# A four-layer graph network on one Trainium2 core: row counts taken from transposed tiles, sorted packs moved among the layers, contiguous segments

## The chip, the cores and the metric

One core of one Trainium2 chip runs the whole kernel in one launch. The metric is the device time of that launch in microseconds. The profile's engines are PE (matrix), DVE (vector), ACT (scalar), POOL (GpSimd) and SP (DMA issue).

## What is computed

`x` is 2048 x 128, `adj` is 2048 x 2048, non-negative and sparse, with the heaviest rows at the top. Four layers follow each other, each with a residual and a layer norm `LN` over 128 features:

```python
x = LN(x + relu(adj @ (x @ k) + b))
d = rsqrt(adj.sum(1) + 1e-6)
x = LN(x + (d[:, None] * (adj + I) * d) @ (x @ w))
x = LN(x + x @ W_self + (adj @ x / clip(adj.sum(1), 1)) @ W_neigh)
m = gelu((x @ msg_w[:, :D].T)[:, None] + (x @ msg_w[:, D:].T)[None] + msg_b)
agg = einsum('ijd,ij->id', m, adj)
h = gelu(concat([x, agg]) @ upd_w.T + upd_b) + x
x = LN(x + LN(h) * ln_w + ln_b)
```

## The kernel before, in words

**Layers 1 to 3.** SP loads the transposed `adj` in 16 tiles of 1 MB, which stay in SBUF. DVE adds them up as they land (L838) for the row sums. PE multiplies (L1012) in chunks of 512 rows, c = 0 to 3; ACT copies each product out (`copy_Y`, L539), PE projects it (`project`), and DVE's `norms(l, ...)` adds the residual and normalises. `s_zfree` tells PE that DVE has read a projection.

**Order of rows.** The fourth layer gives its first 64 rows in full (`dense`: PE broadcasts a row of `adj`, ACT takes 2 x 1024 gelus, DVE multiplies and sums, L923). The other rows go by lists of neighbours, in tiles of 128 rows sorted by their number of non-zeros, so that tile t needs only `SLOTS[t]` slots. Tile 0 is rows 64 to 127, each split over two partitions. For the sort, SP loads `adj` once more in 15 row tiles, ACT counts non-zeros by a sum of signs (`count_signs`, L530), DVE makes a key per row (L877), PE broadcasts the keys (`broadcast_keys`), and DVE and ACT count how many keys lie above each (L883, L600), which is the rank. POOL scatters row numbers by rank to DRAM (L451), SP reads them back, DVE makes `perm` (L894), and `load_rows(t)` on POOL gathers the rows of tile t (L432) into one of two buffers.

**Pack.** `pack(t)` on DVE turns 128 gathered rows into `SLOTS[t]` pairs of weight and column. It splits the row into `SEGS[t]` segments, takes eight maxima of each (L788) and their positions (L791), joins the 8 x SEGS candidates to keys and sorts them in rounds of eight (L808, L812). Segment g is the elements g, g+nseg, g+2 nseg and so on: `src[:, g::nseg]`.

**Message loop.** It walks over groups of 4 slots, 73 in all; POOL gathers one row of `table` per slot and partition (L489) into a ring of eight groups; DVE adds the source term (L936), ACT takes the gelu (L666) and makes diagonals of weights (L683), PE sums. Each engine's order is written out by hand with fixed lags. At the end of tile t DVE runs `pack(FIRST_LATE + t)`, and POOL after the gathers of tile t issues `load_rows(t + 5)`. Four updates (L947 on) end groups of tiles. `take_rows` on POOL and `cast_parts` on ACT split the 64 dense rows into three bf16 parts, in four pieces, each a DMA and five steps that alternate between the two engines (L414 to L418, L550 to L554). If any row overflows its slots or segment, a flag runs all rows in full after the loop.

## Time and profile before

| | us |
|---|---|
| median of 3 runs (705.6 to 709.1) | 707.67 |
| the profiled execution | 707.02 |
| its span, first to last instruction | 705.2 |
| busy PE, DVE, ACT, POOL | 414.9, 538.2, 352.6, 352.5 |
| granted TensorE clock, mean | 0.817 |

The span is what the trace shows; 1.8 us of this execution lie around it. A row of the timeline has its start and its length in microseconds; in brackets stand the idle time ahead of it and what ended that.

### The profile page before, as it was taken

What the parts mean: (1) busy time and instruction counts of PE and PEld (TensorE: products, weight loads), DVE (VectorE), ACT (ScalarE), POOL (GpSimd) and SP (SyncE); (2) the same over time, 40 slices, a digit from 0 to 9 for tenths busy, and PEclk for the clock granted to TensorE, in tenths of its full rate; (3) what the DMA queues carried; (4) which work ended last, traced back from release to release, by engine and by line L of the source; (5) the groups of instructions that cost most, each with busy time, mean ns of one, the idle gap of its engine ahead of it and who ended that gap; (6) DMA issues with size and microseconds to landing.
All of it is one profiled execution on the core that took longest, in us unless ns stands there. A gap on an engine that the chain in (4) does not pass through costs nothing.

```text
span 705.2 us, 6415 instructions
## 1 busy us (share of the span) xinstructions
PE 414.9 (59%) x1566; PEld 232.0 (33%) x1582; DVE 538.2 (76%) x1613; ACT 352.6 (50%) x636; POOL 352.5 (50%) x400
## 2 busy tenths in 40 slices
PE   6999878979995889725544352723326433334440
PEld 2445435445443644412322231312113212222230
DVE  3873518964998495688668989898799999899843
ACT  0007654730230239937955764943658543756660
POOL 4010003255320037777777777777717766777321
PEclk9999998989997979977976957767587667677975
DMA  9996882003311025441382323332313333222100
GB/s 343 411 416 207 292 298 60 0 5 94 93 63 61 20 78 158 110 117 53 51 117 53 115 53 116 116 115 57 108 23 100 113 110 110 67 60 60 38 16 16
DMA packets 30210, 79.22 MB, mean 112 GB/s; under 512 B 8533, under 2 KB 18378, under 8 KB 24282
## 3 DMA queue, kind: packets, MB, share of 16 engines
q0 software_dynamic: 13456, 39.53, 20.8%
q1 hardware_dynamic: 15408, 38.73, 15.1%
q10 hardware_dynamic: 1306, 0.53, 0.3%
q8 instruction: 13, 0.21, 0.1%
q14 instruction: 27, 0.22, 0.1%
HBM read 73.33 MB, written 5.37 MB: 112 GB/s over the span
## 4 chain that ended last, share of the span: by engine, by line
DVE 37%; ACT 15%; POOL 14%; issue 13%; PE 11%; DMA 8%; POOLq 0%; DVEq 0%; SPq 0%; ACTq 0%
POOL adjT_sb L489 10%; PE ps L1012 10%; DVE cpos L791 9%; DVE cand L788 8%; ACT adjT_sb L660 7%; DVE adjT_sb L923 4%; DMA pack_in<-in_adj 4%; ACT adjT_sb L683 4%; DVE hid L883 3%; DVE keys L808 2%; POOL rows_by_rank L451 2%; DVE pairs L812 2%; ACT signs L530 1%; ACT adjT_sb L666 1%; DMA adjT_sb<-msg_dst_rows,jslot 1%
## 5 line engine op out<-in xcount | busy, mean ns | idle before, releaser
L489 POOL DMA_INDIRECT adjT_sb<-msg_dst_rows,jslot x269 | 261.1, 971 | 124.1 <-issue 78.0
L1012 PE MATMUL psB<-parts,sel_bf 128*128 128x512 bf16 x240 | 91.6, 475 | 204.8 <-DVE adjT_sb L923 200.9
L923 DVE SCALAR_TENSOR_TENSOR adjT_sb<-adjT_sb,psB 128x1024 f32<-128x1024 f32 x128 | 151.1, 1218 | 34.7 <-ACT adjT_sb L660 34.4
L660 ACT ACTIVATE adjT_sb<-adjT_sb 128x1024 f32<-128x1024 f32 x128 | 140.5, 1140 | 61.3 <-DVE adjT_sb L923 61.2
L1012 PE MATMUL ps<-adjT_sb,X 128*128 128x512 f32 x256 | 115.6, 608 | 6.7 <-DMA adjT_sb<-in_adjT 6.6
L1012 PEld LDWEIGHTS psB<-parts,sel_bf 128*128 128x128 bf16 x256 | 18.5, 106 | 253.2 <-DVE adjT_sb L923 248.2
L1012 PE MATMUL ps<-adjT_sb 128*128 128x128 f32 (+1 forms) x538 | 85.6, 310 | 25.0 <-ACT adjT_sb L666 24.9
L1012 PEld LDWEIGHTS ps<-adjT_sb 128*128 128x128 f32 x538 | 84.7, 227 | 42.3 <-issue 31.1
L791 DVE FIND_INDEX8 cpos<-cand,pack_in 128x8 uint32<-128x64 f32 (+3 forms) x160 | 76.0, 500 | 0.0
L683 ACT ACTIVATE adjT_sb<-ident,wslot 128x128 f32<-128x128 f32 x233 | 74.3, 389 | 0.0
L788 DVE MAX8 cand<-pack_in 128x8 f32<-128x64 f32 (+3 forms) x160 | 67.3, 496 | 6.5 <-DMA pack_in<-in_adj,perm 6.3
L1012 PEld LDWEIGHTS ps<-adjT_sb,X 128*128 128x128 f32 x256 | 49.2, 196 | 65.1 <-issue 64.6
L666 ACT ACTIVATE adjT_sb<-adjT_sb 128x512 f32<-128x512 f32 (+2 forms) x73 | 42.6, 586 | 45.9 <-DVE adjT_sb L936 45.9
L936 DVE TENSOR_TENSOR adjT_sb<-adjT_sb 128x512 f32<-128x512 f32 (+2 forms) x73 | 46.9, 647 | 17.9 <-DMA adjT_sb<-msg_dst_rows,jslot 16.4
L1012 PE MATMUL ps<-adjT_sb,U 128*128 128x512 f32 x128 | 57.8, 604 | 0.0
L416 POOL TENSOR_TENSOR xs<-xs,parts 128x1024 f32<-128x1024 f32 x4 | 8.5, 2123 | 74.9 <-ACT parts L550 74.9
L530 ACT ACTIVATE signs<-pack_in 128x2048 bf16<-128x2048 f32 (+1 forms) x16 | 29.7, 1856 | 17.1 <-DMA pack_in<-in_adj 16.6
L838 DVE TENSOR_TENSOR parts<-parts,adjT_sb 128x2048 f32<-128x2048 f32 x14 | 32.1, 2292 | 6.0 <-DMA adjT_sb<-in_adjT 6.0
L543 ACT ACTIVATE root<-mv,eps_ln 128x4 f32<-128x4 f32 x20 | 5.8, 292 | 60.2 <-DVE mv L741 60.2
L1012 PEld LDWEIGHTS ps<-adjT_sb,U 128*128 128x128 f32 x128 | 24.2, 195 | 26.6 <-issue 26.6
L432 POOL DMA_INDIRECT pack_in<-in_adj,perm x15 | 14.5, 965 | 36.4 <-DVE cpos L791 29.0
L445 POOL DMA_INDIRECT out<-adjT_sb,perm x15 | 15.3, 1021 | 32.2 <-DVE adjT_sb L750 28.3
(138 smaller groups left out, 502.3 us busy)
## 6 DMA issues: line engine op xcount, KB each, us to landing
adjT_sb<-in_adjT SPq DMA_DIRECT2D x16, 1024.0 KB, 8.1
pack_in<-in_adj SPq DMA_DIRECT2D x15, 1024.0 KB, 4.9
adjT_sb<-msg_dst_rows,jslot POOLq DMA_INDIRECT x269, 2.6
xs<-in_adj POOLq DMA_DIRECT2D x16, 128.0 KB, 3.5
node_rows<-adjT_sb SPq DMA_DIRECT2D x4, 512.0 KB, 3.1
msg_dst_rows<-adjT_sb SPq DMA_DIRECT2D x4, 256.0 KB, 2.3
node_rows<-X SPq DMA_DIRECT2D x4, 256.0 KB, 3.6
X<-in_x SPq DMA_DIRECT2D x1, 768.0 KB, 7.3
```

The lines of the kernel that those rows point to most:

```text
L489: pl.indirect_dma_start(edge[:, g % RING, k, :], None, table, by_row(jslot[:, FIRST[g] + k:FIRST[g] + k + 1])).then_inc(s_gath[g % RING], 16)
L530: act.activation(signs[:, 0:w], pack_in[:, t % 2, 0:w], ACT.Sign, accum_out=plus[:, t:t + 1]).then_inc(s_plus, 1)
L660: act.activation(gel[:, h, :], dT[:, h * HW:(h + 1) * HW], ACT.Gelu, bias=sT[:, bass.ds(col, 1)] if not isinstance(col, int) else sT[:, co ...
L666: act.activation(e, e, ACT.Gelu).then_inc(s_edge, 1)
L683: ins = act.activation(diag[:, g % RING, k, 0:w], (ident if t else sel_f)[:, 0:w], ACT.Copy, scale=wslot[:, f + k:f + k + 1])
L788: ins = nc.vector.max(cand[:, 8 * g:8 * g + 8], src[:, g::nseg])
L791: ins = nc.vector.max_index(cpos[:, 8 * g:8 * g + 8], cand[:, 8 * g:8 * g + 8], src[:, g::nseg])
L838: ins = nc.vector.tensor_tensor(acc_rows, adjT_sb[:, 0, :] if J == 1 else acc_rows, adjT_sb[:, J, :], ALU.add)
L883: link(nc.vector.tensor_scalar(rank_junk[:, 0:KW[0]], psB[0][:, 0:KW[0]], keycol[:, k:k + 1], 0.0, ALU.is_gt, ALU.add, accum_out=above[:, ...
L923: nc.vector.scalar_tensor_tensor(out=junk[:, h, :], in0=gel[:, h, :], scalar=1.0, in1=psB[h][:, :], op0=ALU.mult, op1=ALU.mult, accum_out= ...
L936: nc.vector.tensor_tensor(e, e, (sxu[:, q % XR, 0:D] if t else SV).unsqueeze(1).to_broadcast([P, n, D]), ALU.add).then_inc(s_pair, 1)
L1012: return nc.tensor.matmul(out_, l, r, start=start, stop=stop)
```

## The change

The signs are taken by ACT from each transposed tile as it lands (bf16), DVE adds the 16 sign tiles up, PE turns the sum into counts by row (`count_columns`) and broadcasts them (`broadcast_counts`), and DVE makes the keys between the chunks of the first layer's `norms`; the second load of `adj` goes away. The ranks follow that `norms` (7 columns on DVE, 8 on ACT). `pack(1)` now stands ahead of the second layer's `norms`, `pack(2)` and `pack(3)` ahead of the third's, `pack(4)` behind it. All four pieces of `take_rows` come behind `load_rows(3)`. Segments are contiguous, over a second copy of `adj` with its columns dealt out anew by the host (`adjS`); the table is stored in the same order, by 16 DMAs in place of 4. Tile 0 has 30 slots in place of 36.

```diff
-SLOTS = [36, 42, 25, 21, 18, 16, 15, 14, 13, 12, 12, 11, 10, 9, 8, 7]
-SEGS = [16, 32, 16, 16, 16] + [8] * 5 + [4] * 6
-MAXC = 8 * max(SEGS)
+SLOTS = [30, 42, 25, 21, 18, 16, 15, 14, 13, 12, 12, 11, 10, 9, 8, 7]
+SEGS = [8, 16, 16, 16, 8, 8, 16, 8, 8, 8] + [4] * 6
+MAXS = max(SEGS)
+SB = 16
+SEGW = N // MAXS
+MAXC = 8 * MAXS
...
-FIRST_LATE = 4
-KEYS_AFTER = 5
+FIRST_LATE = 5
+RA = 8
 NS = T - 1
 
-KW = [HW, NS * P - HW]
...
+        key_bc = pack_in[:, 0, :]
+        row_ids = pack_in[:, 1, :].bitcast(I32)
...
-        rank_junk = hid[:, :, :, :].rearrange("p a t d -> p (a t d)")
+        rank_junk = hid[:, :, :, :].rearrange("p a t d -> p (a t d)").bitcast(BF16)
+        sign_in = [pack_in[:, 0, :].bitcast(BF16)[:, 0:N], pack_in[:, 0, :].bitcast(BF16)[:, N:2 * N],
+                   XT2.bitcast(BF16)[:, 0:N], XT2.bitcast(BF16)[:, N:2 * N]]
...
-            for t in range(1, T):
-                if t >= 3:
-                    sp.wait_ge(s_plus, t - 2)
-                sp.dma_start(pack_in[:, t % 2, :], adj[t * P:(t + 1) * P, :]).then_inc(s_nat[t % 2], 16)
-            sp.wait_ge(s_plus, T - 2)
-            sp.dma_start(pack_in[:, 0, 0:N // QV], adjV).then_inc(s_vin, 16)
+            sp.wait_ge(s_kb, H)
+            sp.dma_start(pack_in[:, 1, 0:N // QV], adjV).then_inc(s_vin, 16)
 
             sp.wait_ge(s_order, 16 * NS)
...
             tiles = lambda tab: tab.rearrange("(t p) d -> p t d", p=P)
+            spots = table.rearrange("(r b a c) d -> r c a b d", r=TC, b=SB, c=NC)
             for c in range(NC):
                 sp.wait_ge(s_Dnc, c + 1)
-                sp.dma_start(tiles(table)[:, c * TC:(c + 1) * TC, :], Dn[:, c * TC:(c + 1) * TC, :]).then_inc(s_tab, 16)
+                for r in range(TC):
+                    sp.dma_start(spots[r, c], Dn[:, c * TC + r, :]).then_inc(s_tab, 16)
             for c in range(NC):
...
             def load_rows(t):
-                if t == 1:
-                    pl.wait_ge(s_plus, T - 1)
-                elif t == 2:
-                    pl.wait_ge(s_plus, T)
-                    pl.wait_ge(s_pfree, 1)
-                else:
+                if t > 1:
                     pl.wait_ge(s_pfree, t - 1)
-                pl.indirect_dma_start(pack_in[:, t % 2, :], None, adj, by_row(perm[:, t - 1:t])).then_inc(s_pin[t % 2], 16)
+                b = (t + 1) % 2
...
-            for k in range(2):
-                take_rows(k)
             pl.wait_ge(s_rank, 1)
             for k in range(NS):
                 pl.indirect_dma_start(order, by_row(rank_i[:, k:k + 1]), ids[:, k, :], None).then_inc(s_order, 16)
             pl.wait_ge(s_perm, 1)
-            for t in range(1, 3):
+            for t in range(1, 4):
                 load_rows(t)
-            for k in range(2, QG * H):
+            for k in range(QG * H):
                 take_rows(k)
-            for t in range(3, 5):
+            for t in range(4, 6):
                 load_rows(t)
...
-                if t + 5 < T:
-                    load_rows(t + 5)
+                if t + 6 < T:
+                    load_rows(t + 6)
...
+            for J in range(T):
+                act.wait_ge(s_adjT[J], 16)
+                if J >= 4:
+                    act.wait_ge(s_sgadd, max(J - 4, 1))
+                act.activation(sign_in[J % 4], adjT_sb[:, J, :], ACT.Sign).then_inc(s_sg, 1)
...
-            act.wait_ge(s_kb, 1)
-            for k in range(NS):
-                if k >= 2:
-                    act.wait_ge(s_arank, k - 1)
-                o = k % 2 * HW
-                act.activation(signs[:, o:o + KW[1]], psB[1][:, 0:KW[1]], ACT.Sign, bias=keycol[:, k:k + 1], scale=-1.0,
-                               accum_out=above[:, 1, k:k + 1]).then_inc(s_arank, 1)
+
+            act.wait_ge(s_kb, H)
+            for k in range(RA):
+                if k:
+                    act.wait_ge(s_arank, k)
+                act.activation(signs[:, 0:NS * P], key_bc[:, P:N], ACT.Sign, bias=keycol[:, k:k + 1], scale=-1.0,
+                               accum_out=above[:, k:k + 1]).then_inc(s_arank, 1)
...
-                if k + 2 < QG * H:
-                    cast_parts(k + 2)
+                for i in ((0, 1), (2,), (), (3,))[k]:
+                    cast_parts(i)
...
+                L = (N if t else N // QV) // nseg
+                by_seg = lambda v: v.rearrange("p (s k) -> p s k", k=8)
+                first = by_seg(seg_f[:, :])[:, 0:nseg * (L // SEGW):L // SEGW, :]
                 c, p, col = cand[:, 0:C], cpos[:, 0:C], cwork[:, 0:C]
-                src = pack_in[:, t % 2, 0:(N if t else N // QV)]
+                b = (t + 1) % 2
+                src = pack_in[:, b, 0:(N if t else N // QV)]
                 if t:
-                    dve.wait_ge(s_pin[t % 2], 16 * ((t + 1) // 2))
+                    dve.wait_ge(s_pin[b], 16 * ((t + 1) // 2))
                 else:
                     dve.wait_ge(s_vin, 16)
                 for g in range(nseg):
-                    ins = nc.vector.max(cand[:, 8 * g:8 * g + 8], src[:, g::nseg])
+                    ins = nc.vector.max(cand[:, 8 * g:8 * g + 8], src[:, g * L:(g + 1) * L])
                 link(ins)
                 for g in range(nseg):
-                    ins = nc.vector.max_index(cpos[:, 8 * g:8 * g + 8], cand[:, 8 * g:8 * g + 8], src[:, g::nseg])
+                    ins = nc.vector.max_index(cpos[:, 8 * g:8 * g + 8], cand[:, 8 * g:8 * g + 8], src[:, g * L:(g + 1) * L])
...
+            def add_signs(J):
+                dve.wait_ge(s_sg, J + 1)
+                if J > 1:
+                    dve.wait_ge(s_sgadd, J - 1)
+                nc.vector.tensor_tensor(signs[:, :], sign_in[0] if J == 1 else signs[:, :], sign_in[J % 4], ALU.add).then_inc(s_sgadd, 1)
 
             dve.wait_ge(s_adjT[0], 16)
             for J in range(1, T):
...
                 ins = nc.vector.tensor_tensor(acc_rows, adjT_sb[:, 0, :] if J == 1 else acc_rows, adjT_sb[:, J, :], ALU.add)
                 if J < T - 1:
                     link(ins)
+                if J > 2:
+                    add_signs(J - 2)
             ins.then_inc(s_accall, 1)
...
-            norms(0, relu_add, scaled=True)
-
-            dve.wait_ge(s_plus, T - 1)
-            nc.vector.scalar_tensor_tensor(out=keycol[:, :], in0=plus[:, 1:T], scalar=float(N), in1=rid[:, :],
-                                           op0=ALU.mult, op1=ALU.add).then_inc(s_key, 1)
+            def make_keys(c):
+                if c == 0:
+                    dve.wait_ge(s_cols, 1)
+                    nc.vector.tensor_copy(plus[P - GV:, 0:1], psS[1][P - GV:, T:T + 1])
+                    link(nc.vector.tensor_copy(plus[:, 1:T], psS[1][:, T + 1:2 * T]))
+                    nc.vector.scalar_tensor_tensor(out=keycol[:, :], in0=plus[:, 1:T], scalar=float(N), in1=rid[:, :],
+                                                   op0=ALU.mult, op1=ALU.add).then_inc(s_key, 1)
+                elif c <= H:
+                    h = c - 1
+                    dve.wait_ge(s_half, c)
+                    nc.vector.scalar_tensor_tensor(out=key_bc[:, h * HW:(h + 1) * HW], in0=psB[1][:, :], scalar=float(N),
+                                                   in1=row_ids[:, h * HW:(h + 1) * HW], op0=ALU.mult, op1=ALU.add).then_inc(s_kb, 1)
+
+            norms(0, relu_add, scaled=True, behind=make_keys)
+            dve.wait_ge(s_key, 1)
+            dve.wait_ge(s_kb, H)
+            for k in range(RA, NS):
+                link(nc.vector.tensor_scalar(rank_junk[:, 0:NS * P], key_bc[:, P:N], keycol[:, k:k + 1], 0.0,
+                                             ALU.is_gt, ALU.add, accum_out=above[:, k:k + 1]))
+            dve.wait_ge(s_arank, RA)
+            link(nc.vector.tensor_scalar(above[:, 0:RA], above[:, 0:RA], -0.5, 0.5 * (NS * P - 1), ALU.mult, ALU.add))
+            nc.vector.tensor_scalar(rank_i[:, :], above[:, :], 0.0, float(NS * P - 1), ALU.max, ALU.min).then_inc(s_rank, 1)
             pack(0)
-            dve.wait_ge(s_key, 1)
-            dve.wait_ge(s_kb, 1)
-            for k in range(NS):
-                link(nc.vector.tensor_scalar(rank_junk[:, 0:KW[0]], psB[0][:, 0:KW[0]], keycol[:, k:k + 1], 0.0,
-                                             ALU.is_gt, ALU.add, accum_out=above[:, 0, k:k + 1]))
-            dve.wait_ge(s_arank, NS)
-
-            nc.vector.tensor_scalar(rank_f[:, 0:HW // P], above[:, 1, 0:HW // P], -0.5, 0.5 * KW[1], ALU.mult, ALU.add)
-            link(nc.vector.tensor_scalar(rank_f[:, HW // P:], above[:, 1, HW // P:], -0.5, 0.5 * (KW[1] - 1), ALU.mult, ALU.add))
-            link(nc.vector.tensor_tensor(rank_f[:, :], rank_f[:, :], above[:, 0, :], ALU.add))
-            nc.vector.tensor_scalar(rank_i[:, :], rank_f[:, :], 0.0, float(NS * P - 1), ALU.max, ALU.min).then_inc(s_rank, 1)
-
-            norms(1, dis_add)
             dve.wait_ge(s_pld, 16)
             nc.vector.tensor_scalar(perm[:, :], ids[:, :, 0], 0.0, float(N - 1), ALU.max, ALU.min).then_inc(s_perm, 1)
             pack(1)
+
+            norms(1, dis_add)
             pack(2)
+            pack(3)
             norms(2, self_add)
-            pack(3)
+            pack(4)
...
-            def broadcast_keys():
-                pe.wait_ge(s_key, 1)
-                pe.wait_ge(s_zfree, NC)
-                for k in range(NS):
-                    h, i = divmod(k * P, HW)
-                    ins = mm(psB[h][:, i:i + P], keycol[:, k:k + 1].to_broadcast([P, P]), ident[:, :])
-                ins.then_inc(s_kb, 1)
+            def count_columns():
+                pe.wait_ge(s_sgadd, T - 1)
+                for t in range(T):
+                    ins = mm(psS[1][:, T + t:T + t + 1], signs[:, t * P:(t + 1) * P], ones_bf[:, 0:1])
+                ins.then_inc(s_cols, 1)
+
+            def broadcast_counts(h):
+                if h:
+                    pe.wait_ge(s_kb, h)
+                else:
+                    pe.wait_ge(s_key, 1)
+                    pe.wait_ge(s_rowsum, 1)
+                for q in range(HW // CW):
+                    o = h * HW + q * CW
+                    ins = mm(psS[q], ones_bf[:, :], signs[:, o:o + CW])
+                ins.then_inc(s_half, 1)
...
-                    if l == 1 and J == KEYS_AFTER:
-                        broadcast_keys()
...
-                if l == 1 and c == 0:
-                    pe.wait_ge(s_rank, 1)
...
-                    t = c * TC + i
-                    ins = mm(ps[2][:, i * D:(i + 1) * D], XT[:, t * P:(t + 1) * P], wts[:, MDST, :])
+                    ins = mm(ps[2][:, i * D:(i + 1) * D], XT[:, c * CW + i:(c + 1) * CW:TC], wts[:, MDST, :])
...
                     if l == 0 and c == 1:
                         row_sums()
+                        count_columns()
+                    if l == 0 and c >= 2:
+                        broadcast_counts(c - 2)
...
+    spot = np.arange(N)
+    r, b, a1, c = spot // CW, spot // (N // TC // SB) % SB, spot // NC % (P // SB), spot % NC
+    adjS = a["adj"][:, c * CW + (a1 * SB + b) * TC + r]
     arrays = {
...
+        "adjV": adjS[P - GV:P].reshape(GV, QV, N // QV).transpose(1, 0, 2).reshape(P, N // QV),
```

DVE's order from the start of the program, before (`parts` holds the running row sums):

```order
L838 TENSOR_TENSOR parts<-adjT_sb 128x2048
L838 TENSOR_TENSOR parts<-parts,adjT_sb 128x2048 x14
L848 SCALAR_TENSOR_TENSOR hid<-psB,X 128x512
L738 BN_STATS bn<-hid 128x6 x4
L741 BN_AGGR mv<-bn 128x2 x4
L748 RECIPROCAL rstd<-root 128x4
```

and of the change:

```order
L830 TENSOR_TENSOR parts<-parts,adjT_sb 128x2048 x2
L825 TENSOR_TENSOR signs<-pack_in 128x2048
L830 TENSOR_TENSOR parts<-parts,adjT_sb 128x2048
L825 TENSOR_TENSOR signs<-signs,U 128x2048
L830 TENSOR_TENSOR parts<-parts,adjT_sb 128x2048
```

From there a second add per tile follows each first one, 15 in all, two of them behind the last tile and ahead of the first `norms`.

DVE's order around the ranks, before (L883 is a rank column, L859 opens the second layer's `norms`):

```order
L831 TENSOR_SCALAR jslot<-cwork,quarter 128x36
L883 TENSOR_SCALAR hid,above<-psB,keycol 128x1024 x15
L887 TENSOR_SCALAR rank_f<-above 128x8
L888 TENSOR_SCALAR rank_f<-above 128x7
L889 TENSOR_TENSOR rank_f<-rank_f,above 128x15
L890 TENSOR_SCALAR rank_i<-rank_f 128x15
L859 SCALAR_TENSOR_TENSOR hid<-psB,dis,X 128x128 x4
```

and of the change, at the end of `pack(1)` (L855 opens the second layer's `norms`):

```order
L794 MAX keys<-pairs 128x8 x2
L802 SCALAR_TENSOR_TENSOR cjunk,twice<-keys 128x41
L805 TENSOR_SCALAR wbits<-keys 128x42
L807 TENSOR_SCALAR jtop<-keys 128x42
L809 SCALAR_TENSOR_TENSOR wslot<-keys,wbits 128x42
L814 TENSOR_SCALAR jslot<-jtop 128x42
L855 SCALAR_TENSOR_TENSOR hid<-psB,dis,X 128x128 x4
```

A whole pack, which waits for the gathered rows of tile 1, has moved in front of the second layer's `norms`; the ranks have moved further ahead of it.

ACT's order ahead of the third layer's first `copy_Y`, of the change (L553 copies a transposed chunk, L545 to L549 are one piece of `cast_parts`, L534 is `copy_Y`):

```order
L553 ACTIVATE U<-psB 128x512
L545 ACTIVATE parts<-xs 128x1024
L547 ACTIVATE parts<-xs 64x1024
L549 ACTIVATE parts<-xs 32x1024
L553 ACTIVATE U<-psB 128x512 x2
L545 ACTIVATE parts<-xs 128x1024
L547 ACTIVATE parts<-xs 64x1024
L549 ACTIVATE parts<-xs 32x1024
L534 ACTIVATE YT<-ps 128x512 x2
```

Four such pieces stand there where two stood before; the other two had been ahead of the ranks.

## Rows read from the trace of the kernel before

**Rows 1.** DVE timeline, 89 to 677 us: start, length, line, operation, idle before.

```profile
89.11 0.87 DVE L773 TENSOR_SCALAR U<-X,dis 128x128 f32<-128x128 f32 x4
...
108.25 0.18 DVE L877 SCALAR_TENSOR_TENSOR keycol<-plus,rid 128x15 f32<-128x15 f32 x1 [18.28 <-ACT signs L530]
...
123.47 1.99 DVE L831 TENSOR_SCALAR jslot<-cwork,quarter 128x36 uint32<-128x36 f32 x1
...
145.90 0.17 DVE L890 TENSOR_SCALAR rank_i<-rank_f 128x15 uint32<-128x15 f32 x1
...
176.24 5.54 DVE L788 MAX8 cand<-pack_in 128x8 f32<-128x64 f32 x32 [6.30 <-DMA pack_in<-in_adj,perm]
...
218.81 0.69 DVE L865 TENSOR_TENSOR U<-psB,X 128x512 f32<-128x512 f32 x1
...
223.82 0.69 DVE L865 TENSOR_TENSOR U<-psB,X 128x512 f32<-128x512 f32 x1
...
676.52 1.15 DVE L936 TENSOR_TENSOR adjT_sb<-adjT_sb 128x512 f32<-128x512 f32 x2
```

**Rows 2.** POOL timeline: first and last gather of the loop.

```profile
256.18 0.95 POOL L489 DMA_INDIRECT adjT_sb<-msg_dst_rows,jslot  x1 [42.38 <-DMA msg_dst_rows<-adjT_sb]
...
660.16 0.95 POOL L489 DMA_INDIRECT adjT_sb<-msg_dst_rows,jslot  x1 [0.30 <-issue]
```

**Rows 3.** ACT timeline: first cast of pieces three and four, third layer's first copy.

```profile
182.63 1.06 ACT L550 ACTIVATE parts<-xs 128x1024 bf16<-128x1024 f32 x1 [14.82 <-DMA xs<-in_adj]
...
195.23 1.06 ACT L550 ACTIVATE parts<-xs 128x1024 bf16<-128x1024 f32 x1 [4.33 <-DMA xs<-in_adj]
...
203.86 0.60 ACT L539 ACTIVATE YT<-ps 128x512 f32<-128x512 f32 x1
```

**Rows 4.** PE timeline: third layer, first projection, wait for DVE, last projection.

```profile
204.52 0.49 PE L1012 MATMUL psB<-wts,YT 128*128 128x128 f32 x2 [0.94 <-ACT YT L539]
...
223.84 1.11 PE L1086 MATMUL ps<-ident,X 128*128 128x128 f32 x4 [8.62 <-DVE X L750]
...
243.20 0.39 PE L1012 MATMUL psB<-wts,U 128*128 128x128 f32 x2
```

**Rows 5.** The chain in order of time: start us, us, what (first maxima of two packs).

```profile
364.78 4.19 DVE cand L788 x8
...
629.74 3.93 DVE cand L788 x4
```

**Rows 6.** Groups by line and form: count | busy us, mean ns | idle before.

```profile
L489 POOL DMA_INDIRECT adjT_sb<-msg_dst_rows,jslot x269 | 261.1, 971 | 124.1 <-issue 78.0 <-DMA msg_dst_rows<-adjT_sb 42.4 <-PE ps L1012 2.7
L923 DVE SCALAR_TENSOR_TENSOR adjT_sb<-adjT_sb,psB 128x1024 f32<-128x1024 f32 x128 | 151.1, 1218 | 34.7 <-ACT adjT_sb L660 34.4
...
L838 DVE TENSOR_TENSOR parts<-parts,adjT_sb 128x2048 f32<-128x2048 f32 x14 | 32.1, 2292 | 6.0 <-DMA adjT_sb<-in_adjT 6.0
...
L791 DVE FIND_INDEX8 cpos<-cand,pack_in 128x8 uint32<-128x512 f32 x24 | 24.7, 1048 | 0.0
L788 DVE MAX8 cand<-pack_in 128x8 f32<-128x512 f32 x24 | 24.3, 1080 | 0.0
...
L791 DVE FIND_INDEX8 cpos<-cand,pack_in 128x8 uint32<-128x256 f32 x40 | 23.5, 608 | 0.0
L788 DVE MAX8 cand<-pack_in 128x8 f32<-128x256 f32 x40 | 21.3, 603 | 0.0
L883 DVE TENSOR_SCALAR_CACHE_REDUCE hid<-psB,keycol 128x1024 f32<-128x1024 f32 x15 | 19.3, 1284 | 0.5
...
L808 DVE MAX8 keys<-pairs 128x8 f32<-128x128 f32 x30 | 7.3, 286 | 0.5
...
L812 DVE MATCH_REPLACE8 pairs<-keys,pairs 128x128 f32<-128x128 f32 x22 | 5.9, 276 | 0.0
...
L808 DVE MAX8 keys<-pairs 128x8 f32<-128x256 f32 x12 | 4.5, 418 | 0.2
...
L812 DVE MATCH_REPLACE8 pairs<-keys,pairs 128x256 f32<-128x256 f32 x10 | 4.0, 409 | 0.0
```

**Rows 7.** DMA issues: queue, count, KB each, median us to landing.

```profile
msg_dst_rows<-adjT_sb SPq DMA_DIRECT2D x4, 256.0 KB, 2.3
```

67 lines of the change are left out of this document (25 added, 42 removed).

## The prediction, made blind

> **What bounds the kernel now.** I read the page first (busy time and slices), then the timelines of DVE, ACT, POOL and PE for the layers, then the chain in order of time for the message loop, and the groups by form for prices. Two stretches matter.
>
> *The layers, 0 to 256 us.* The reader sees DVE idle for 18.3 us from the end of the first `norms` at 90.0 until the last signs are counted, then `pack(0)` until 125.5, then the ranks until 146.1 [rows 1]; PE stands still for the keys and again for the ranks. From there 30.2 us pass until the rows of tile 1 lie in SBUF, and DVE spends 176.2 to 218.8 on packs 1 and 2, while the third layer's product is already there: PE does its first projection at 204.5 [rows 1, 4]. The first gather of the loop goes out at 256.2 [rows 2].
>
> *The loop, 256 to the end.* A gather costs POOL 971 ns and 78.0 us of issue gaps over 256 intervals, 0.30 us each [rows 6]; over a whole tile I count 1.264 us per instruction, between 0.971 + 0.30 and a little less. Through tiles 0 and 1 (78 gathers and 2 others, 101.1 us, to 357.3) POOL is the bound, since `pack(5)` starts at 364.8, only 7.5 us after them [rows 5]. Behind that DVE is the bound: ten tiles end until `pack(15)` starts at 629.7 [rows 5], while POOL, with 303 instructions x 1.264 = 383 us of work in the 404.9 from its first gather to the end of its last, waits for 22 [rows 2]. During a pack ACT and PE stand nearly still.
>
> **The change, part by part.** Durations are from the profiled execution, 707.0 us with a span of 705.2; the median of the runs, 707.7, is 0.7 above it.
>
> *Signs and counts.* ACT's 16 signs fit under the loads (one tile per 2.7 us). DVE has now 15 more adds of 128 x 2048 bf16. No row shows a bf16 add. The upper end is the same count in f32, 2.29 us, the lower end the same number of bytes, 1.22 us for 1024 f32 [rows 6]. I take 1.22, since the row with the same bytes in and out is the nearest. With the 2.29 of the row sums and 0.2 of links this is 3.75 us per tile, over the 2.7 us at which tiles land: the adds end at about 68 (before, the row sums ended at 52). The first `norms` formerly waited for ACT behind signs; it has now two key steps of 1.3 us in it, and ACT is free. I get its end at 91 (before 90.0 [rows 1]). By the Trainium skill, "VectorE: DVE Perf Modes", section on the tier table, a bf16 `tensor_tensor` of 2048 takes 1224 ns and only f32 takes 2293. By that the sum would stay as it is; no row here can show it.
>
> *Ranks.* 7 columns of 1920 on DVE: 1284 ns for 1024 [rows 6] plus 896 at 1.04 ns, and 0.05 of link, is 2.26, so 15.8 us. ACT's 8 columns, some 2.0 us each, start at 89 and end at 105. Ranks at 107 instead of 146.1. The 30.2 us of scatter, read-back and gather [rows 1] stay: rows of tile 1 at 137.3. `pack(0)`, under 16.9 us, hides in them.
>
> *`pack(1)` ahead of the second `norms`.* Before, `pack(0)` with 128 candidates took 16.9 us [rows 1]; `pack(1)` has the same number and I take 16.9: the second `norms` starts at 154.2, though PE has had its product for some 20 us by then. Before, it came right after the ranks of 146.1. So most of the 39 us of earlier ranks is lost here; what stays is one pack that is done.
>
> *The third layer.* After its first chunk and the residual of its second (5.0 us per chunk [rows 1], then a projection and a transpose) ACT copies the first transposed chunk at 162.7, and only then begins the pieces of `cast_parts`. They come 12.6 us apart and the last takes 8.6 until `copy_Y` [rows 3]: 3 x 12.6 + 8.6 = 46.4 us, so `copy_Y` at 209.1 against 203.9. DVE's packs 2 and 3 (some 28 us) end at 201, before that. **ACT and POOL's pieces are late next.** From the first to the last projection of the third layer PE needed 39.1 us, 8.6 of them waiting for DVE [rows 4]; the 30.5 left remain, plus some 2 us because PE starts slowly after 7 us of idle (four transposes behind its wait of before took 1.11 us [rows 4]), less 3 us of smaller waits: 29.5. Last projection done at 239, before at 243.6. So the loop starts 4.8 us earlier; the table goes out by 16 stores of 64 KB instead of 4 of 256 KB (2.3 us to landing [rows 7]), the last of a chunk issued 1 us later, for which I charge 0.6. **First gather at 252.0, 4.2 us earlier.** `pack(4)` runs under the slow first gathers.
>
> *The loop.* (a) Six gathers fewer in tile 0, in the stretch that POOL bounds: 6 x 1.264 = 7.6. (b) Contiguous segments. MAX8 over 256 and 512 elements takes 603 and 1080 ns with a stride, a slope of 1.86 ns; on the contiguous `pairs` 286 and 418 for 128 and 256, a slope of 1.03 [rows 6]. The index search goes 608 and 1048 against 276 and 409 for MATCH_REPLACE8, the nearest contiguous row. With 8 segments of 256: 8 x (0.185 + 0.199) = 3.1 us per pack; with 4 of 512, extended by 1.04 ns per element, 4 x (0.40 + 0.37) = 3.1. Behind tile 1 nine packs (7 to 15) get this, 27.9, and as each pack now stands one tile earlier, one of 8 segments is replaced by one of 4 (1.1) and `pack(6)` with 16 short segments costs 0.8 less than `pack(5)` did: 29.8. (c) One pack fewer behind tile 1: 4 x (1.08 + 1.05) us for the segments and some 1.5 for the sort [rows 6], 10 us, of which I take 2.5 to have covered ACT: 7.5. Sum 44.9: the span from first gather to the end, 449.0 [rows 2], would be 404.1. (d) POOL's own floor: 263 gathers and 33 others, 296 x 1.264 = 374.1, then 2.6 for the landing and the 28.7 from the last group's source term to the end [rows 1]: 405.4. The two meet, and queues that take turns being late lose a little: I take 407.
>
> Sum: 252.0 + 407 = 659, plus 1.8 around the span: **661 us**, 6.5% below the profiled execution's 707.0.
>
> **The rivals.**
>
> *Slots and flag (slower).* If one row of tile 0 had over 30 non-zeros in its half, or 8 in a segment, the flag would run all 2048 rows in full: 2048 x 2 x 1.22 [rows 6] is 5.0 ms more, from the first such row on. The reference's `adj` has at most 30 per half row there, and at most 7 per contiguous segment as dealt out. 2 in 100; then over 5,600 us.
>
> *The adds count elements, not bytes.* 15 x 1.07 = 16 us on DVE, all in front of the ranks, and everything behind shifts: 677. For it: f32 is all that the trace shows. 10 in 100.
>
> *A stride is not what makes MAX8 slow.* The contiguous rows are of another tile and of fewer elements. Then (b) is lost, and some 3 us of the layers: 693. 7 in 100. Part of this is a case of its own: a step that stays within one 16-byte line would be free, so that only the 8-segment packs gain, and the six packs of 4 segments (3.1 each) keep their price: 679. The Trainium skill, "SBUF — State Buffer", section on the port swizzle, says so ("4 fp32"). The trace speaks against it: the stride of 4 elements (512 per segment) and that of 8 lie on the same slope of 1.86 [rows 6]. 4 in 100.
>
> *POOL sets the whole loop.* Its waits for DVE of before, 22 us at `load_rows` and the ring [rows 2], could stay, as its look-ahead is a tile at most. 252 + 405 + up to 20: 672 to 679, say 676. 15 in 100.
>
> *The layers give more.* If pieces of casts overlap better or PE's waits shrink to nothing, the loop starts at 244 and POOL's floor holds: 651. 12 in 100.
>
> **How the numbers follow.** The forecast, 652 to 669, has 50 in 100, and the cases above hold the rest. The range of 8 in 10 takes in the 16 us of the bf16 add and the step rule on one side, the better layers on the other: 646 to 683. A measurement of this kernel can tell about 0.5% from no change. Faster by over that 0.95, within it 0.02 (the stride rival and the element rival together, 709), slower 0.03 (the flag, and a POOL or DMA loss that I don't see).
>
> **What would show it.** DVE's adds of `signs` near 1.22 us, ending near 68; `rank_i` near 107; the second `norms` directly behind `pack(1)` near 154; `copy_Y` of the third layer behind the last cast near 209; first gather near 252; MAX8 on 256 near 0.42 and on 512 near 0.68 us; last gather near 628. I would be wrong if the strided time per element stayed, if the adds took 2.29, or if POOL waited over 20 us in the loop.

## The result, and the profile after

The changed kernel takes **679.95 us** (median of 4 runs, 679.5 to 682.1) against 708.4 for the kernel before on the same chip: a ratio of 0.960, 95% interval 0.956 to 0.963. The forecast was 661, its range 646 to 683. So it is faster, by 28 us where 46 were forecast. The profiled execution took 682.1 us with a span of 680.2.

The span falls into two parts. From its first instruction to the first gather it is 273.2 us (forecast 252.0, before 256.2 [rows 2]); from there to its end it is 407.0 (forecast 407, before 449.0). The loop gave what was forecast. The layers were to give 4 us and lost 17.

DVE's timeline, to be read beside [rows 1]: start us, length us, line, operation, and in brackets the idle time before it and what ended it. L825 adds signs, L887 is a rank column, L774 opens `pack(1)`, L855 and L861 open the norms of layers 2 and 3.

```profile
23.38 1.23 DVE L825 TENSOR_TENSOR signs<-pack_in 128x2048 bf16<-128x2048 bf16 x1 [3.61 <-ACT pack_in L525]
...
66.13 2.56 DVE L825 TENSOR_TENSOR signs<-signs,U 128x2048 bf16<-128x2048 bf16 x2
...
74.88 0.18 DVE L728 RECIPROCAL rstd<-root 128x4 f32<-128x4 f32 x1 [4.16 <-ACT root L538]
...
80.91 0.69 DVE L844 SCALAR_TENSOR_TENSOR hid<-psB,X 128x512 f32<-128x512 f32 x1 [2.60 <-PE psB L1014]
...
98.44 2.21 DVE L887 TENSOR_SCALAR_CACHE_REDUCE hid<-pack_in,keycol 128x1920 bf16<-128x1920 f32 x1
...
114.44 0.17 DVE L891 TENSOR_SCALAR rank_i<-above 128x15 uint32<-128x15 f32 x1
...
138.38 0.17 DVE L894 TENSOR_SCALAR perm<-ids 128x15 uint32<-128x15 int32 x1 [14.75 <-DMA ids<-rows_by_rank]
...
144.93 3.19 DVE L774 MAX8 cand<-pack_in 128x8 f32<-128x128 f32 x16 [6.38 <-DMA pack_in<-in_adjS,perm]
...
161.09 1.13 DVE L855 SCALAR_TENSOR_TENSOR hid<-psB,dis,X 128x128 f32<-128x128 f32 x4
...
227.77 0.69 DVE L861 TENSOR_TENSOR U<-psB,X 128x512 f32<-128x512 f32 x1 [20.93 <-PE psB L1014]
```

The adds take 1.22 us each and end at 68.6, both as forecast. The first norms end at 98.4 instead of 91. `rank_i` comes at 114.4, 31 us earlier than before and 7 later than forecast, and every row down to the second norms, at 161.1, is late by about the same 7 us. The last row shows DVE idle for 20.9 us in front of layer 3, its packs long done.

One execution is one draw. Seven of the versions below have the same code as the changed kernel up to `rank_i`, and in their traces and this one it comes at 111.5 to 116.8. So differences of a few us between two traces in this stretch say little by themselves; the medians of the times say more.

ACT's timeline, beside [rows 3]: the last root of the second norms (L538), the first transposed copy (L553), the casts (L545 to L549), and layer 3's `copy_Y` (L534).

```profile
164.05 0.30 ACT L538 ACTIVATE root<-mv,eps_ln 128x4 f32<-128x4 f32 x1 [20.35 <-DVE mv L721]
...
176.91 0.30 ACT L538 ACTIVATE root<-mv,eps_ln 128x4 f32<-128x4 f32 x1 [3.99 <-DVE mv L721]
177.12 0.58 ACT L553 ACTIVATE U<-psB 128x512 f32<-128x512 f32 x1
177.60 1.05 ACT L545 ACTIVATE parts<-xs 128x1024 bf16<-128x1024 f32 x1
...
222.16 1.05 ACT L549 ACTIVATE parts<-xs 32x1024 bf16<-32x1024 f32 x1 [2.23 <-POOL xs L427]
223.23 0.60 ACT L534 ACTIVATE YT<-ps 128x512 f32<-128x512 f32 x1
```

The first cast starts at 177.6, not at 162.7, because all four roots stand ahead of it: the first at 164.1, the last at 176.9. From there to `copy_Y` it is 45.6 us, forecast 46.4. PE's timeline, beside [rows 4], shows who waits, and POOL's, beside [rows 2], when the loop starts and sends its last gather:

```profile
223.88 0.79 PE L1014 MATMUL psB<-wts,YT 128*128 128x128 f32 x2 [12.50 <-ACT YT L534]
...
256.33 0.46 PE L1014 MATMUL psB<-wts,U 128*128 128x128 f32 x2
```

```profile
273.24 0.94 POOL L492 DMA_INDIRECT adjT_sb<-msg_dst_rows,jslot  x1 [48.55 <-DMA msg_dst_rows<-adjT_sb]
...
648.64 0.94 POOL L492 DMA_INDIRECT adjT_sb<-msg_dst_rows,jslot  x1 [0.30 <-issue]
```

PE's third product was ready at 211.4 and waited 12.5 us for ACT. Once in the loop, POOL goes from 273.2 to 649.6 for 296 instructions, 1.27 us each (forecast 1.264), and its waits for other engines there sum to 1.5 us; before they were some 22.

The groups by line and form, beside [rows 6]: count, then busy us and mean ns of one.

```profile
L492 POOL DMA_INDIRECT adjT_sb<-msg_dst_rows,jslot x263 | 254.8, 969 | 128.4 <-issue 78.3 <-DMA msg_dst_rows<-adjT_sb 48.5 <-PE ps L1014 1.5
...
L777 DVE FIND_INDEX8 cpos<-cand,pack_in 128x8 uint32<-128x512 f32 x24 | 16.0, 685 | 0.0
L774 DVE MAX8 cand<-pack_in 128x8 f32<-128x512 f32 x24 | 14.8, 679 | 0.0
L777 DVE FIND_INDEX8 cpos<-cand,pack_in 128x8 uint32<-128x256 f32 x40 | 15.9, 419 | 0.0
L774 DVE MAX8 cand<-pack_in 128x8 f32<-128x256 f32 x40 | 13.5, 410 | 0.0
```

MAX8 over 512 elements fell from 1080 to 679 ns and over 256 from 603 to 410 (forecast 0.68 and 0.42), the index search from 1048 to 685 and from 608 to 419. The chain's last starts of packs, beside [rows 5]:

```profile
372.80 3.12 DVE cand L774 x16
...
554.49 2.40 DVE cand L774 x4
```

Behind 554.5 the chain holds no pack any more, where before it held one at 629.7: from 567.8 to the last gather it now runs over POOL. In the chain's shares by engine POOL went from 14% to 25% and DVE from 37% to 27%.

### The profile page after: what moved, and what is told of

Same layout as the page of the kernel before. It is cut to its first block, busy times and chain, and to the rows that moved or that the text cites. A ratio compares the mean times of both kernels' runs of the same rounds, so it can differ in the third digit from the quotient of the medians.

```text
span 680.2 us, 6248 instructions
## 1 busy us (share of the span) xinstructions
PE 422.6 (62%) x1544; PEld 237.1 (35%) x1560; DVE 495.6 (73%) x1535; ACT 352.1 (52%) x599; POOL 346.9 (51%) x397
## 4 chain that ended last, share of the span: by engine, by line
DVE 27%; POOL 25%; issue 15%; ACT 14%; PE 10%; DMA 6%; ACTq 1%; SPq 0%; POOLq 0%; DVEq 0%
POOL adjT_sb L492 18%; PE ps L1014 6%; ACT adjT_sb L640 5%; DVE cpos L777 4%; PE psB L1014 4%; DVE cand L774 3%; ACT adjT_sb L663 3%; DVE parts L830 3%; DVE adjT_sb L925 3%; DVE hid L887 2%; POOL rows_by_rank L454 2%; DVE signs L825 2%; DMA adjT_sb<-in_adjT 1%; POOL out L450 1%; DMA xs<-in_adj 1%
## 5 line engine op out<-in xcount | busy, mean ns | idle before, releaser
L492 POOL DMA_INDIRECT adjT_sb<-msg_dst_rows,jslot x263 | 254.8, 969 | 128.4 <-issue 78.3
L925 DVE SCALAR_TENSOR_TENSOR adjT_sb<-adjT_sb,psB 128x1024 f32<-128x1024 f32 x128 | 151.1, 1218 | 31.6 <-ACT adjT_sb L640 31.2
L1014 PE MATMUL ps<-adjT_sb,X 128*128 128x512 f32 x256 | 118.7, 621 | 7.3 <-DMA adjT_sb<-in_adjT 7.3
L454 POOL DMA_INDIRECT rows_by_rank<-ids,rank_i x15 | 14.6, 974 | 108.6 <-DVE rank_i L891 104.3
L938 DVE TENSOR_TENSOR adjT_sb<-adjT_sb 128x512 f32<-128x512 f32 (+3 forms) x72 | 46.0, 642 | 32.6 <-DMA adjT_sb<-msg_dst_rows,jslot 26.4
L777 DVE FIND_INDEX8 cpos<-cand,pack_in 128x8 uint32<-128x128 f32 (+2 forms) x136 | 50.8, 395 | 0.0
L646 ACT ACTIVATE adjT_sb<-adjT_sb 128x512 f32<-128x512 f32 (+3 forms) x72 | 41.7, 580 | 13.6 <-DVE adjT_sb L938 13.6
L774 DVE MAX8 cand<-pack_in 128x8 f32<-128x128 f32 (+2 forms) x136 | 42.7, 388 | 6.5 <-DMA pack_in<-in_adjS,perm 6.4
L538 ACT ACTIVATE root<-mv,eps_ln 128x4 f32<-128x4 f32 x20 | 5.9, 294 | 72.1 <-DVE mv L721 72.1
L534 ACT ACTIVATE YT<-ps 128x512 f32<-128x512 f32 x12 | 7.1, 593 | 64.0 <-PE ps L1014 64.0
L1014 PE MATMUL psB<-wts,YT 128*128 128x128 f32 x96 | 20.3, 347 | 29.4 <-ACT YT L534 29.4
L1014 PEld LDWEIGHTS psB<-wts,YT 128*128 128x128 f32 x96 | 17.2, 248 | 38.5 <-ACT YT L534 32.1
```

Source lines behind the costliest of these rows:

```text
L454: pl.indirect_dma_start(order, by_row(rank_i[:, k:k + 1]), ids[:, k, :], None).then_inc(s_order, 16)
L492: pl.indirect_dma_start(edge[:, g % RING, k, :], None, table, by_row(jslot[:, FIRST[g] + k:FIRST[g] + k + 1])).then_inc(s_gath[g % RING], 16)
L646: act.activation(e, e, ACT.Gelu).then_inc(s_edge, 1)
L774: ins = nc.vector.max(cand[:, 8 * g:8 * g + 8], src[:, g * L:(g + 1) * L])
L777: ins = nc.vector.max_index(cpos[:, 8 * g:8 * g + 8], cand[:, 8 * g:8 * g + 8], src[:, g * L:(g + 1) * L])
L925: nc.vector.scalar_tensor_tensor(out=junk[:, h, :], in0=gel[:, h, :], scalar=1.0, in1=psB[h][:, :], op0=ALU.mult, op1=ALU.mult, accum_out= ...
```

## The experiments

### One part alone: contiguous segments, slots, stores

**Strided segments.** All the rest of the change stays; segments, columns, slots and stores are those of before.

```diff
-SLOTS = [30, 42, 25, ...
-SEGS = [8, 16, 16, 16, 8, 8, 16, 8, 8, 8] + [4] * 6
+SLOTS = [36, 42, 25, ...
+SEGS = [16, 32, 16, 16, 16] + [8] * 5 + [4] * 6
-src[:, g * L:(g + 1) * L]
+src[:, g::nseg]
```

> Segments as before: every nseg-th element, the numbers of segments of before, columns in their own order, 36 slots in tile 0, 4 stores. To be read against the kernel with 36 slots (687.6 expected). Theory (contiguous segments took DVE out of the bound): pack(1) takes 8 us more, so the first gather comes at about 279; DVE bounds the loop behind tile 1, which is that of before less one pack, 441; time about 722. Rival (one pack fewer in the loop was enough, POOL bounds it anyway): loop at 415, time 696.

Measured: 714.8 us, a ratio of 1.010 (1.005 to 1.016). Without the contiguous segments nothing of the gain is left, and the kernel is about 1% slower than the one before. The theory was right in kind; its 722 was 7 too high. The groups by form of this run:

```profile
L774 DVE FIND_INDEX8 cpos<-cand,pack_in 128x8 uint32<-128x512 f32 x24 | 24.7, 1046 | 0.0
L771 DVE MAX8 cand<-pack_in 128x8 f32<-128x512 f32 x24 | 24.2, 1067 | 0.0
...
L771 DVE MAX8 cand<-pack_in 128x8 f32<-128x256 f32 x40 | 21.3, 602 | 0.0
```

The old prices are back, in the new order of instructions, so it is the stride and nothing else in the change that the prices per instruction hang on. `pack(1)` takes 25.4 us instead of 16.1, and POOL waits 14.5 us in the loop for DVE to free the row buffer. The loop takes 437.4 us.

**36 slots in tile 0**, one number changed (`SLOTS[0]`, 30 to 36):

> Tile 0 has 36 slots again. Theory (POOL bounds the loop from its first gather to its last): six gathers of 1.264 us, the loop grows by 7.6, time 687.6. Rival (DVE bounds the loop behind tile 1, and POOL makes up for it later): under 3 us more, 680 to 683.

Measured: 686.6 us, a ratio of 0.971 (0.966 to 0.976). That is 6.7 us more than the changed kernel, for which six gathers had been priced at 7.6; in the two traces the loop is 4.9 us longer (411.9 against 407.0). The two runs together price the segments: 714.8 - 686.6 = 28 us, of which 25.5 lie in the loop (437.4 against 411.9). This is the net price, with what the new order of columns costs (the 16 stores, and a slower product on PE, both below) already paid.

**Four stores of the table instead of 16**, in the wrong order of rows: this kernel leaves out the dealing of rows that the segments need, and only its time counts.

```diff
-for r in range(TC):
-    sp.dma_start(spots[r, c], Dn[:, c * TC + r, :])
+sp.dma_start(tiles(table)[:, c * TC:(c + 1) * TC, :], Dn[:, c * TC:(c + 1) * TC, :])
```

> The table is stored by 4 DMAs of 256 KB, as before, instead of 16 of 64 KB, in the wrong order of its rows for this kernel's column numbers, so the messages come from other rows. Theory (SP's issue of 0.57 us each sets when the table is there): the last store's issue to the first gather goes from 4.3 to 2.3 us, the first gather from 273.2 to 271.2, time 678. Rival (the stores are hidden): 680. The loop stays at 407 in both, unless the gathers of other rows land differently.

Measured: 678.5 us, a ratio of 0.958 (0.953 to 0.962), which by time alone is not told apart from 0.960. The trace does: from the start of ACT's last copy of the table to the first gather it is 3.2 us (264.91 to 268.12), as before, and 4.95 in the changed kernel (268.29 to 273.24). The 16 stores cost 1.7 us; 0.6 had been charged. SP's timeline, first the changed kernel, then this run:

```profile
268.91 2.41 SPq L336 DMA_DIRECT2D msg_dst_rows<-adjT_sb  x4
```

```profile
265.53 0.38 SPq L334 DMA_DIRECT2D msg_dst_rows<-adjT_sb  x1
```

SP needs 2.41 us to issue the last chunk's four stores and 0.38 for the one, and the first gather follows 1.9 and 2.2 us behind the end of that. So on one queue it is the issue that costs, as the theory said. The rest of the 5.1 us by which the first gather is earlier here is the draw of the execution, and the loop is 2.3 us longer, over other rows.

### What holds the layers

**Two cast pieces earlier.** Pieces 0 and 1 of `take_rows` move ahead of `load_rows(3)` on POOL, and on ACT in front of the second norms' roots.

```diff
 copy_Y(1, 0)
+copy_Y(1, 1)
+for k in range(2):
+    cast_parts(k)
+roots(NC)
...
-for i in ((0, 1), (2,), (), (3,))[k]:
+for i in ((2,), (3,), (), ())[k]:
```

> Two of the four pieces of take_rows and cast_parts are moved forward, on POOL ahead of load_rows(3), on ACT behind the second layer's second copy_Y, where ACT idles 143.7 to 164. Theory (the pieces hold the third layer's first copy_Y, and all that follows): that copy goes from 223.2 to about 212, when its product is ready; the first gather goes from 273.2 to about 262, the loop stays at 407, time about 669. Rival (DVE's packs 2 and 3 hold the third layer): they end at 206.7 and would now end 1 to 2 us later, the first gather stays within 2 us of 273, time 680. Second rival (POOL's loop gives the gain back): first gather at 262, loop longer by 5 or more.

Measured: 673.1 us, a ratio of 0.951 (0.947 to 0.956). The first gather goes out at 260.5, and layer 3's `copy_Y` at 212.1 now waits for PE and no longer for casts. So the casts did hold layer 3. The time missed the theory's 669, and the trace shows a new wait: the first root of the second norms stood behind piece 1, and DVE waited 5.9 us for it.

**Only ACT's order.** Nothing moves but the three casts of piece 0, one each between the roots:

```diff
 roots(NC)
 copy_Y(1, 2)
+cast(0, 0)
 roots(NC + 1)
 copy_Y(1, 3)
+cast(0, 1)
 roots(NC + 2)
+cast(0, 2)
 roots(NC + 3)
```

> The changed kernel with nothing moved but ACT's order: the three casts of piece 0 stand one by one between the roots of the second norms' last chunks, where the changed kernel does all four roots and the first transposed copy before any cast. It tests the step of the prediction that put the first cast at 162.7 while the trace has it at 177.6. Theory (ACT's four roots stood ahead of the casts, and everything behind waits for the chain of pieces): piece 0 is done by the last root, three pieces are left, the third layer's first copy_Y comes two whole pieces and 8.6 us behind it, near 212 (PE's product is ready at 211) instead of 223.2, the first gather near 262.5 instead of 273.2, 669 to 671 in all. Rival (a cast between two roots holds the next root, and the second norms end later by what is won): second norms end over 5 us later, 675 to 680.

Measured: 668.5 us, a ratio of 0.943 (0.938 to 0.948). ACT's timeline, from the last root of the second norms to layer 3's `copy_Y`:

```profile
176.57 0.30 ACT L538 ACTIVATE root<-mv,eps_ln 128x4 f32<-128x4 f32 x1 [2.39 <-DVE mv L726]
...
211.04 1.05 ACT L548 ACTIVATE parts<-xs 32x1024 bf16<-32x1024 f32 x1 [2.23 <-POOL xs L427]
212.12 0.60 ACT L534 ACTIVATE YT<-ps 128x512 f32<-128x512 f32 x1
```

The last root comes at 176.6, as in the changed kernel (176.9), so a cast between two roots costs next to nothing (`rank_i` was 0.8 us earlier here, the last root 0.3); `copy_Y` comes 11.1 us earlier, at 212.1, and the first gather at 258.2. From `copy_Y` to the last projection it is 29.3 us instead of 33.6, since PE now waits 2.2 us for ACT and not 12.5, and its first projections behind that run at the full clock (0.39 us for two matmuls, 0.63 in the changed kernel). This is the step that the prediction had wrong, undone by order alone.

**`pack(1)` behind the second norms**, on top of the two early pieces:

```diff
-pack(1)
 norms(1, dis_add)
+pack(1)
 pack(2)
```

> The version with two cast pieces moved ahead of the third layer, and pack(1) moved from ahead of the second norms to behind it. Theory (pack(1) stands in front of a product that PE finished some 20 us before): the second norms starts near 139 instead of 160 and ends near 162 instead of 183; DVE then has packs 1, 2 and 3 (some 42 us) to do before the third norms, so layer 3 is then held by DVE until 204 to 206 instead of by PE until 212, and the first gather goes out at 250 to 254 instead of 260.5: 663 to 667 in all against 673. Rival (ACT is the bound there: the cast pieces hold the roots of the second norms whatever its start): second norms ends near 175, no more than 3 us gained, 670 to 673.

Measured: 679.9 us, a ratio of 0.957 (0.951 to 0.962): no gain over 673.1. It is rather worse, but the two intervals overlap, and of the 12.4 us by which this trace's first gather is later, 5.3 are there at `rank_i` already. The second norms did begin at 142.8, but ACT had the two pieces in front of its first root, and DVE waited 28 us for that: this is the rival's mechanism. Then POOL's `load_rows(3)` waited until `pack(1)` had freed the buffer, and with it the two last pieces behind it. Neither theory had this second wait. The second norms ended at about 187, where the theory had 162 and the rival 175.

**`pack(3)` behind the third norms as well**, its row load behind the last piece:

> As the version with pack(1) behind the second norms, and pack(3) moved behind the third (its row load behind the last cast piece): DVE then has only packs 1 and 2 before the third norms. Theory (POOL sets the pace of the loop, and DVE has time in the first tiles' gathers): the third norms starts near 195 to 198, as soon as PE has its product, the first gather goes out near 241 to 246, and the loop keeps its 407: 650 to 656 in all. Rival (DVE's two packs, 3 and 4, behind the third norms are not hidden): the loop grows by up to 13 us, 660 to 667, which is no gain over the version with pack(3) ahead.

Measured: 673.0 us, a ratio of 0.951 (0.946 to 0.957). The loop takes 408.5 us, so two packs behind the third norms are hidden, as the theory said. Its time, 650 to 656, was missed, since the layers are held by the same root: the first gather comes at 262.7, not at 241 to 246. DVE's and ACT's timelines:

```profile
139.91 1.13 DVE L861 SCALAR_TENSOR_TENSOR hid<-psB,dis,X 128x128 f32<-128x128 f32 x4 [1.89 <-PE psB L1020]
...
170.56 0.18 DVE L734 RECIPROCAL rstd<-root 128x4 f32<-128x4 f32 x1 [28.10 <-ACT root L540]
```

```profile
149.99 1.06 ACT L547 ACTIVATE parts<-xs 128x1024 bf16<-128x1024 f32 x1 [6.88 <-DMA xs<-in_adj]
153.28 1.05 ACT L549 ACTIVATE parts<-xs 64x1024 bf16<-64x1024 f32 x1 [2.23 <-POOL xs L425]
...
169.15 1.05 ACT L551 ACTIVATE parts<-xs 32x1024 bf16<-32x1024 f32 x1 [2.23 <-POOL xs L427]
170.23 0.30 ACT L540 ACTIVATE root<-mv,eps_ln 128x4 f32<-128x4 f32 x1
```

ACT itself works 5.9 of the 27 us from 142 to 169. A piece is a load, three casts and two subtractions on POOL with a wait between each two, and `cast_parts` written as one block makes the root wait for all of it.

### What makes the first norms late

**Small loads behind the signs.** ACT issues its 14 loads of weights and rows two at a time behind the signs of tiles 3 to 9, not ahead of the first sign.

```diff
-for k, w in enumerate(wlist):
-    act.dma_start(wts[:, k, :], w)
...
 act.activation(sign_in[J % 4], adjT_sb[:, J, :], ACT.Sign)
+for dst, v in small[2 * (J - 3):2 * (J - 2)] if J > 2 else ():
+    act.dma_start(dst, v)
```

> The changed kernel with ACT's 14 small loads (weights and rows) issued two at a time behind its signs of tiles 3 to 9 instead of ahead of the first sign. Theory: DVE's wait of 3.61 us for the first sign goes, the adds end near 65 instead of 68.6, and the first norms, the ranks and the whole follow by about 3.5 us: 676 to 677. Rival (PE's products of the first layer and ACT's copies set the first norms, not the adds): rank_i stays within 1 us of where it was and the time at 680; or the small loads now hold back the signs, and the adds end later.

Measured: 675.7 us, a ratio of 0.953 (0.948 to 0.958). DVE's timeline:

```profile
62.16 2.55 DVE L823 TENSOR_TENSOR signs<-signs,U 128x2048 bf16<-128x2048 bf16 x2
...
74.64 0.69 DVE L842 SCALAR_TENSOR_TENSOR hid<-psB,X 128x512 f32<-128x512 f32 x1 [0.58 <-PE psB L1012]
...
107.34 0.17 DVE L889 TENSOR_SCALAR rank_i<-above 128x15 uint32<-128x15 f32 x1
```

The adds end at 64.6, 4.0 earlier, and `rank_i` comes at 107.3, 7.1 earlier than in the changed kernel's trace and 4.1 earlier than in any other with that kernel's code. The time is 4.3 us below the changed kernel's, so the 4 us are the small loads'. The other 3 us lie at PE, and the windows of both traces show where (us, busy of PE, PEld, DVE, ACT, POOL, granted clock, DMA share, GB/s), first the changed kernel, then this run:

```profile
56.00:62.00 6.00, 0.14 (x1) 0.17 (x2) 5.93 (x4) 4.17 (x3) 0.00 (x0) 0.71 0.00 0
62.00:70.00 8.00, 8.00 (x25) 4.61 (x25) 7.65 (x9) 0.60 (x1) 0.00 (x0) 0.58 0.00 0
...
77.00:84.00 7.00, 6.95 (x16) 3.62 (x18) 3.18 (x16) 0.55 (x2) 0.00 (x0) 0.61 0.00 0
```

```profile
56.00:62.00 6.00, 4.10 (x12) 2.55 (x13) 5.97 (x4) 1.75 (x2) 0.00 (x0) 0.71 0.00 0
62.00:70.00 8.00, 8.00 (x54) 5.93 (x53) 4.36 (x12) 1.98 (x3) 0.00 (x0) 0.71 0.00 1
...
77.00:84.00 7.00, 6.75 (x22) 2.73 (x20) 6.09 (x23) 0.92 (x3) 0.00 (x0) 1.00 0.00 1
```

In the changed kernel PE did 0.14 us of work in the six from 56 to 62, waiting for ACT's `copy_Y`, which stands behind the signs; after that it was granted 0.58 to 0.65 of its clock, so mostly the lower level of 1.2 GHz, until 84. Here PE worked 4.1 of those six us and was back at 2.4 GHz by 77. It is tempting to put the one down to the other, but other traces speak against it. With the changed kernel's code up to here, and 0.29 and 0.54 us of work in the same six, the runs with four stores and with the two early pieces also had 1.00 from 77 to 84. And two later versions with the small loads late and 4.1 and 4.3 us of work had 0.81 and 0.91 there. So when the clock comes back differs from one execution to the next, and these 3 us are not shown to be gained by the change.

### POOL or DVE in the loop

**`pack(4)` back in the loop**, four packs ahead of it instead of five:

```diff
-FIRST_LATE = 5
+FIRST_LATE = 4
 norms(2, self_add)
-pack(4)
```

> The changed kernel with pack(4) put back into the loop (four packs ahead of it instead of five; the row loads follow, each one tile later), all else as changed. Theory (behind the first gather POOL sets the pace: it never waits in the loop of the changed kernel, and its issue train of 296 instructions takes 375 of the 407 us): one more pack of some 10 us on DVE is mostly hidden, the stretch from the first gather to the end goes from 407 to 407 to 411, the whole to 680 to 684. Rival (DVE and POOL meet, as the prediction's two sums of 404.1 and 405.4 said): the loop grows by the 7.5 us that step (c) had priced, to 415, the whole to 687 to 688, and POOL waits for DVE by 7 us or more.

Measured: 689.4 us, a ratio of 0.972 (0.967 to 0.976), 9.5 us more than the changed kernel; the loop takes 415.4 us (+8.4). The rival was right about the time. Its other sign, 7 us or more of waits of POOL for DVE, did not come: they are 3.6 us. The waits of DVE in the loop, in us in total, times, longest, first of the changed kernel, then of this run:

```profile
DVE adjT_sb L938 <- ACT adjT_sb L625: 6.3, 1, 6.3
```

```profile
DVE adjT_sb L937 <- ACT adjT_sb L625: 16.4, 1, 16.4
```

It is one wait, at the head of the loop, for ACT's copies of the source terms: 16.4 us, of which `pack(4)` had filled 10. The pack was free there and is not free one tile later. That POOL never waits did not mean that DVE had time: POOL runs up to eight groups ahead, and the end is set by both: of the 8.4 us, 4.8 lie between POOL's first and last gather, and 3.6 behind the last.

### Built from what was found

**All pieces spread.** Small loads late, `pack(1)` behind the second norms, `pack(3)` behind the third, and each cast step on its own between roots and copies:

```diff
 roots(0)
+cast(0, 0)
 copy_Y(0, 2)
 roots(1)
+cast(0, 1)
...
+cast(1, 0)
+cast(1, 1)
 copy_Y(1, 0)
+cast(1, 2)
...
 roots(NC + 1)
+cast(2, 0)
```

> The changed kernel with the small loads behind the signs, pack(1) behind the second norms, pack(3) behind the third, and the cast pieces spread one by one: piece 0 between ACT's roots of the first norms, piece 1 behind ACT's ranks (its subtractions behind the scatters on POOL), piece 2 between the last roots of the second norms, piece 3 behind the first transposed copy. No root waits for a whole piece any more. Theory (in the version with pack(3) moved, the second norms' first root stood 28 us behind two whole pieces, so its early start was lost): the second norms runs from about 134 to 156, layer 3's first copy_Y comes some 30 us behind its end, at 186 to 190 instead of 214, the first gather at 235 to 239, the loop keeps its 408: 645 to 650. Rival (packs 1 and 2, some 31 us of DVE behind the second norms plus the wait for tile 1's rows, or the POOL's wait for the row loads before piece 2, set layer 3): first gather at 245 to 250, 655 to 660.

Measured: 651.2 us, a ratio of 0.915 (0.910 to 0.919). ACT's and POOL's timelines:

```profile
188.34 0.60 ACT L544 ACTIVATE YT<-ps 128x512 f32<-128x512 f32 x1 [6.22 <-PE ps L1035]
```

```profile
235.46 0.94 POOL L440 DMA_INDIRECT pack_in<-in_adjS,perm  x1 [52.28 <-DVE cpos L798]
236.75 0.96 POOL L504 DMA_INDIRECT adjT_sb<-msg_dst_rows,jslot  x1 [0.35 <-DMA msg_dst_rows<-adjT_sb]
...
284.38 0.95 POOL L446 DMA_INDIRECT adjT_sb<-node_rows,perm  x1 [8.28 <-DMA node_rows<-adjT_sb]
```

`copy_Y` at 188.3 and the first gather at 236.8 are both as expected. The time is just above the 645 to 650 expected. The loop was to take 408 us and took 417.4 in this execution, the longest of the four: POOL waited 8.3 us for the second table, whose last parts now leave after tile 0's gathers. The waits of the next two versions at the same place are 1.2 and 1.7 us, and their loops take 410.1 and 411.5.

**Stores on two queues**, on top of that version: ACT issues two of the last chunk's four table stores, behind its last copy of the table.

> As the version before it in this call, with two of the last chunk's four table stores issued by ACT instead of all four by SP. Theory (each issue takes SP 0.57 us, so the fourth leaves 1.7 us after the first): 1.1 us less from the last copy of the table to the first gather, and 1 us less in all, which the times can hardly tell; the interval on POOL from DVE's and ACT's last work to the first gather in the profile tells it. Rival: the landing of the last store sets it, and nothing moves.

Measured: 648.3 us, a ratio of 0.913 (0.906 to 0.920), not told apart from the version before. From ACT's last copy of the table to the first gather it is 4.9 us, no less than the 4.95 of the changed kernel. The last issue does end about a microsecond sooner behind the copy, but the first gather comes 2.8 us behind it and no longer 1.9. No gain from the second queue.

**`load_rows(5)` out of the way**, on top of the split stores:

```diff
-for t in range(3, 6):
+for t in range(3, 5):
     load_rows(t)
...
+if g == 1:
+    load_rows(5)
```

> As the version with the split stores, and load_rows(5) on POOL moved from ahead of the first gather to behind the first eight. In the profiles of the last two versions POOL stood at load_rows(5) for 52 to 54 us, until pack(3) had read its buffer at about 235 to 237, and the first gather followed 1.25 to 1.29 us later with no wait left for the table. Theory (load_rows(5) was the last to release the first gather, so the split of the stores could not show): the first gather goes out 1 to 2.5 us earlier, waits for the table's landing alone, and the whole comes to 645 to 647. Rival (the table lands at the same moment anyway, its waits of 0.30 to 0.35 us behind load_rows(5) being the truth): no gain, 648, and the median moves by less than its interval.

Measured over six runs: 649.0 us (645.1 to 655.1; without the slowest 647.3), a ratio of 0.913 (0.909 to 0.917), the same as with the split stores alone. The first gather waits for the table alone (`53.62 <-DMA` in its row), and still comes 5.1 us behind ACT's last copy. So `load_rows(5)` did not hold it, and neither did the queue; the rival was right. Why the stores on two queues land later behind their last issue than those on one stays open.

These last versions give 649 us, 31 below the changed kernel and 62 below the one before as measured beside them (710.7).

## Why the prediction was right in one half and wrong in the other

**Signs and counts.** The price of the bf16 add was right: 1.225 us for 15 of them, and the rival at 2.29 is out. The Trainium skill, "VectorE: DVE Perf Modes", tier table, gives 1224 ns for it; the trace agrees. The end of the adds, 68, was right too, though by luck: a tile took DVE 3.46 us and not 3.75 (whose terms, 2.29, 0.2 and 1.22, give 3.71), and DVE lost 3.6 us to ACT, whose small loads stood ahead of the first sign. The first norms were forecast to end at 91 and ended at 98.4. I had let ACT be free there, but its first root, at 74.6, stands behind the row sums that PE delivers at 72.8. And I had not looked at what the adds' late end does to PE, which starts at the lower clock; in the run with four stores, whose clock was back by 77, they end at 95.5, so some 3 of the 7.4 us are this execution's. With the small loads moved, they end at 91.3.

**Ranks and `pack(1)`.** 2.26 us per column, 30.5 us from `rank_i` to the rows of tile 1 (114.4 to 144.9, forecast 30.2), and 16.1 for `pack(1)` (forecast 16.9) were right. All of it was shifted by 7.

**The third layer: the step that failed.** "After its first chunk and the residual of its second ACT copies the first transposed chunk at 162.7, and only then begins the pieces": the trace has the first cast at 177.6. 7 us of the 14.9 are the shift; 8 are that the order on ACT has all four roots ahead. I had taken the arrival of the data for the start and had not read the queue that the data meets. The run with only ACT's order changed gave 11.5 us by that: its trace has one whole piece less between the last root and `copy_Y`. The chain of pieces itself, 46.4 forecast, took 45.6, and that ACT and POOL's pieces are late next was right: PE waited 12.5 us for them.

**To the first gather.** Forecast 29.5 + 0.5 from `copy_Y` to the last projection's end, measured 33.6 (223.2 to 256.8), since PE had stood still for 12.5 us, not for 7, and the first window behind it was granted 0.72. In the run with four stores the same stretch took 31.2, and with PE's wait nearly gone (only ACT's order) 29.3. From the last projection to the gather 13.0 was forecast, 16.4 measured; 1.1 of the difference are stores under-charged (1.7 for 0.6). Most of the rest is a term that I had put at nothing. The table's product now reads `XT` at a step of four columns (`XT[:, c * CW + i:(c + 1) * CW:TC]`), and PE's timelines show what that costs: first the changed kernel, then the one before, then the strided run, whose columns keep their order.

```profile
257.07 2.03 PE L1014 MATMUL ps<-wts,adjT_sb 128*128 128x128 f32 x8
```

```profile
243.86 1.06 PE L1012 MATMUL ps<-wts,adjT_sb 128*128 128x128 f32 x8
```

```profile
262.95 1.06 PE L1011 MATMUL ps<-wts,adjT_sb 128*128 128x128 f32 x8
```

Behind the last projection this stands twice in the path, 1.0 us each time. The shifts are 7.4, 8.0, 3.7 and 3.4 less 0.5 and 0.8 gained: 21.2, which is what separates 252.0 from 273.2. With the same layers, the run with 36 slots has its first gather at 270.7 and the one with `pack(4)` in the loop at 275.4, so of these 21 us two or three either way are chance. (A slip in the forecast's own numbers is small: 243.6 less 239 is 4.6, not 4.8.)

**The loop** came out at 407.0, as forecast, and its terms were tried one by one: six gathers 4.9 in the loop (forecast 7.6; 6.7 of the whole), contiguous segments 25.5 in the loop (29.8, and 28 of the whole), one pack fewer 8.4 (7.5), and 11.6 with the strided segments (449.0 less 437.4), where DVE has less time to spare. The rival by which POOL sets the loop with its old waits of 22 us falls by the 1.5 us that are left of them. The Trainium skill, "SBUF — State Buffer", section on the DMA port swizzle, gives 4 fp32 as how far one can stride for free, and in the same place says that each access that crosses to a new line of 16 bytes pays. For MAX8 the trace disagrees with the first: 512 elements at a step of four take 1067 ns, contiguous 679. It fits the second, as at that step every element lies in a new line; steps of two and three were not run.

**The sum.** 273.2 + 407.0 = 680.2. The range held it because it reached to 683 for the case of a dear add, which did not happen; the layers' loss had no case of its own. So the total fell within the range for another reason than the one that the range was made for. "The layers give more" had 12 in 100, and nothing had been set aside for the layers giving less.

## What to carry to other kernels

When work is brought forward on one engine, follow each in-order queue that it meets to the instruction in front of it, and not only the moment at which its data is there: four roots of 0.3 us on ACT cost 11 us here, and a block of casts in front of one root made DVE wait for 28. A long chain that alternates between two engines should be written one step at a time between short steps that others wait for. An engine that never waits is not proof that the others have time: undo one unit of work on each to see which of them sets the end. When the layout of data changes, price every instruction that reads it in the new order, and not only the one that the change is for. And before a difference of 3 us between two traces is explained, look at how much the same code differs between two others.

## What the runs showed of the hardware

MAX8 and the index search pay for a stride already at four fp32 elements. For MAX8, 512 elements at a step of four and 256 at a step of eight (1067 and 602 ns) lie 1.82 ns per element apart, contiguous ones (679 and 410) 1.05.

PE pays for a stride too: eight matmuls of 128 x 128 whose weights it loads at a step of four fp32 columns took 2.03 us where they took 1.06 contiguous, both at the full clock.

The granted TensorE clock, after 6 us with 0.14 us of work, stayed between 0.58 and 0.65 for 22 us in which PE was busy all but 0.05 us of the time. In another execution, after 0.29 us of work in the same six, it was back at 1.00 after 15 us (0.54 from 62 to 70, 0.76 from 70 to 77).

SP took 2.41 us to issue four stores of 64 KB and 0.38 for one of 256 KB; the first gather that needed them came 1.9 and 2.2 us behind the end of the issue.
